# A graph layer on eight cores: one tensor of parameters, no bias matmul, and a longer warm-up

## The chip, the cores and the metric

The kernel runs on all 8 cores of one Trainium2 chip, four on each die, with no exchange between them. The time is that of the device in microseconds, for the slowest core. 168.73 us is the median of three runs before the change.

## The reference

Only the parts that cost time are kept. N = 8192 nodes, F = 128 features, everything in float32.

```python
pos = (adj > 0).astype(f32); neg = (adj < 0).astype(f32)
node = concatenate([pos @ x, neg @ x], axis=1) @ node_weight + node_bias   # node_weight 256x128
edge = (adj @ x) @ edge_weight + edge_bias                                  # edge_weight 128x128
out = layernorm(x + relu(node) + edge)
```

The adjacency matrix drawn has no negative entries; the kernel sums them up while it runs, and computes the `neg` half only if the sum shows one.

## The kernel before

Each core owns 1024 rows of the output: 2 blocks of 512 nodes (`COLS`). For each block it walks over 16 units; a unit is 4 tiles of 128 (source nodes) x 512 (own nodes), 1 MB. The 32 units (g = 0 to 31) are taken in the order of `work_order`: the first 12 alternate between the two blocks, then ten of block 0, then ten of block 1.

A tile of the adjacency matrix comes in as float32 and is split in two, since TensorE takes it at full pace only in the rounded type: ScalarE rounds it (`adj_hi`, L353), VectorE subtracts to get the rest (`adj_lo`, L425), and VectorE also makes the mask of positive entries (L418). x is split the same way (L338, L410). For each tile TensorE then runs five matmuls of 512 columns: two with the mask (L561, L562) into `mask_ps`, three with the adjacency (L572 to L574) into `edge_ps`, 20 for a unit. It waits for `mask_ready` and x ahead of the first two of each piece and for `lo_ready` ahead of the other three. Every piece has its own count on these semaphores. ScalarE also sums each unit's negative entries (L344), two units behind.

The order of the loads is written out by hand on SP's queue: x and the adjacency in the order of use, 5 units deep (`RAW_RING`). The first five units come in pieces given by `HEAD` (4 pieces for unit 0, then 2 each), so that the work can start early; the very first piece goes over ScalarE's queue (L367). From unit 5 on, a load waits until the unit five before it has been split and summed (L273). Behind unit 5's load SP issues the two weight transfers (L301, L302). x comes in pieces of 1, 3, 4 and then 8 tiles (`X_PIECES`); the third, for x's tiles 4 to 7, is needed by unit 2.

At the start VectorE zeroes a tile for the warm-up, and TensorE runs `WARM_UP` = 11 matmuls of 512 columns on it (L598), in bfloat16. POOL sets constants and issues two tiny DMAs for the two biases (L331, L332), each one row of 128. TensorE waits for them and spreads them over 128 partitions with a matmul of one row of ones by the 256 bias values (K=1, L601) into `node_out_ps[0]`. VectorE copies the result to `bias_sb` (L431) only after unit 12, in `bias_x`, where it also adds the edge bias to its rows of x (L435).

After unit 24 TensorE projects block 0 with the weights (L580), and the other engines finish that block beside the work on the next; block 1 is finished at the end.

Of the kernel before, what the change touches and what calls it, by code (L numbers as in the profile page):

```python
# [22 lines left out]
F32 = mybir.dt.float32  # L23
# [8 lines left out]
P = 128  # L32
# [7 lines left out]
EPS = 1e-5  # L40
NEG_SCALE = -(2.0 ** 64)
MIXED = 6
HEAD = [4, 2, 2, 2, 2]
NEG_LAG = 2
WARM_UP = 11
X_PIECES = [P, 3 * P, 4 * P] + [8 * P] * 7


# [13 lines left out]
BIAS_AT = 12  # L62


def adj_resnorm(nc, adj, x, w_node, b_node, w_edge, b_edge, out):
    BLOCKS, UNITS = adj.shape[0], adj.shape[1]
    F = w_edge.shape[0]
    SUBS = COLS // P
    ALL = BLOCKS * UNITS
    OWN = BLOCKS * COLS // P * F  # L70
# [6 lines left out]
    HALF = SUBS // 2  # L77
# [26 lines left out]
    with ExitStack() as stack:  # L104
        def sbuf(name, shape, dtype):
            return stack.enter_context(nc.sbuf_tensor(name, shape, dtype))
# [4 lines left out]
        def semaphore(name):  # L111
            return stack.enter_context(nc.semaphore(name))
# [15 lines left out]
        mask_support = sbuf("mask_support", [P, COLS], F32)  # L128
        edge_support = sbuf("edge_support", [P, COLS], F32)
        rest_support = sbuf("rest_support", [P, COLS], F32)  # L130
        w_node_sb = sbuf("w_node_sb", [P, 2, F], F32)
        w_edge_sb = sbuf("w_edge_sb", [P, F], F32)
        bias_row = sbuf("bias_row", [1, 2 * F], F32)
        ones_row = sbuf("ones_row", [1, P], F32)
        bias_sb = sbuf("bias_sb", [P, 2 * F], F32)
        eps_sb = sbuf("eps_sb", [P, 1], F32)
        summed = sbuf("summed", [P, SUBS, F], F32)
        normed = sbuf("normed", [P, SUBS, F], F32)
# [8 lines left out]
        node_out_ps = [psum(f"node_out_ps_{b}", [P, SUBS, F], F32) for b in range(BLOCKS)]  # L147
        edge_out_ps = [psum(f"edge_out_ps_{b}", [P, SUBS, F], F32) for b in range(BLOCKS)]

        w_pos_sb, w_neg_sb = w_node_sb[:, 0], w_node_sb[:, 1]  # L150
        b_node_sb, b_edge_sb = bias_sb[:, 0:F], bias_sb[:, F:2 * F]

        bias_ps = node_out_ps[0][:].rearrange("p s f -> p (s f)")[:, 0:2 * F]
        total_ps = mask_ps[0][0:1, 0:1]
        rest_ps = edge_ps[0]
        rest_out_ps = mask_ps[LAST][:].rearrange("p (s f) -> p s f", f=F)
# [4 lines left out]
        raw_loaded = [semaphore(f"raw_loaded_{slot}") for slot in range(RAW_RING)]  # L161
        x_head_loaded = [semaphore(f"x_head_loaded_{i}") for i in range(X_HEAD)]
        x_loaded = [semaphore(f"x_loaded_{slot}") for slot in range(X_RING)]
        weights_loaded = semaphore("weights_loaded")
        biases_loaded = semaphore("biases_loaded")
        bias_spread = semaphore("bias_spread")
        bias_copied = semaphore("bias_copied")
        constants_set = semaphore("constants_set")
        warm_set = semaphore("warm_set")
        x_hi_ready = semaphore("x_hi_ready")  # L170
# [87 lines left out]
        @block.sync  # L258
        def _(sp):
            def load_x(n):  # L260
                if n < X_HEAD:
                    sp.dma_start(x_raw(n), x_source(n)).then_inc(x_head_loaded[n], 16)
                    return
                if n - X_HEAD >= X_RING:

                    sp.wait_ge(x_lo_ready, n - X_RING + 1)
                sp.dma_start(x_raw(n), x_source(n)).then_inc(x_loaded[(n - X_HEAD) % X_RING], 16)

            def load_unit(g):
                if g >= RAW_RING:  # L270

                    sp.wait_ge(lo_ready, through(g - RAW_RING))
                    sp.wait_ge(negatives_added, g - RAW_RING + 1)  # L273
                sp.dma_start(raw[:, g % RAW_RING], adj_source(g, 0)).then_inc(raw_loaded[g % RAW_RING], 16)

            def load_in_pieces(g):
                for i, (t0, t1) in enumerate(pieces(g)):
                    if (g, i) == (0, 0):
                        continue
                    if g == 0:  # L280
                        for n in x_due(0, i):
                            load_x(n)
                    sp.dma_start(raw[:, g, cols(t0, t1)], adj_source(g, i)).then_inc(head_loaded[piece(g, i) - 1], 16)

            def store(b, s0, s1, nth):
                sp.wait_ge(normed_ready, nth)
                sp.dma_start(out[b, :, s0 * F:s1 * F], normed[:, s0:s1].rearrange("p s f -> p (s f)")).then_inc(stored, 16)

            for n in x_due(0, 0):
                load_x(n)  # L290
            for g in range(ALL):
                if g > 0:
                    for n in range(x_needed(g - 1, TILES), x_needed(g, TILES)):
                        load_x(n)
                if g < len(HEAD):
                    load_in_pieces(g)
                else:
                    load_unit(g)
                if g == RAW_RING:

                    sp.dma_start(w_node_sb[:], w_node.rearrange("(k p) f -> p k f", p=P)).then_inc(weights_loaded, 16)  # L301
                    sp.dma_start(w_edge_sb[:], w_edge).then_inc(weights_loaded, 16)  # L302
                if g == FIRST_DONE + STORE_AT:
                    store(*rounds[0], 1)
            for n in range(1, len(rounds)):
                store(*rounds[n], n + 1)


            sp.wait_ge(flag_ready, 1)
            with sp.If(sp.value_load(none_negative[0:1, 0:1]) == 0):  # L310
                for k in range(ALL):
                    g = ALL + k
                    if k >= RAW_RING:

                        sp.wait_ge(mask_ready, through(g - RAW_RING))
                    n = len(pieces(order.index((k // UNITS, k % UNITS))))
                    sp.dma_start(raw[:, g % RAW_RING].rearrange("p (n w) -> p n w", n=n),
                                 adj[k // UNITS, k % UNITS].rearrange("(n p w) -> p n w", n=n, p=P)).then_inc(
                        raw_loaded[g % RAW_RING], 16)
                for n, span in enumerate(again):  # L320
                    store(*span, len(rounds) + n + 1)
                sp.wait_ge(stored, 16 * (len(rounds) + len(again)))
            with sp.Else():
                sp.wait_ge(stored, 16 * len(rounds))

        @block.gpsimd
        def _(pool):
            pool.memset(eps_sb[:], EPS).then_inc(constants_set, 1)
            pool.memset(ones[:], 1.0).then_inc(constants_set, 1)
            pool.memset(ones_row[:], 1.0).then_inc(constants_set, 1)  # L330
            pool.dma_start(bias_row[:, 0:F], b_node.unsqueeze(0)).then_inc(biases_loaded, 16)  # L331
            pool.dma_start(bias_row[:, F:2 * F], b_edge.unsqueeze(0)).then_inc(biases_loaded, 16)  # L332

        @block.scalar
        def _(act):
# [29 lines left out]


            act.dma_start(raw[:, 0, cols(*pieces(0)[0])], adj_source(0, 0)).then_inc(head_loaded[0], 16)  # L367
            act.wait_ge(constants_set, 3)
            act.activation(std[:, 0:1], eps_sb[:], ACT.Sqrt)
            for g in range(ALL):  # L370
                if g == FIRST_DONE + EVICT_AT:
# [33 lines left out]
        def _(dve):  # L405
# [21 lines left out]

            def bias_x():

                dve.wait_ge(bias_spread, 1)  # L430
                dve.tensor_copy(bias_sb[:], bias_ps).then_inc(bias_copied, 1)  # L431
                dve.wait_ge(bias_copied, 1)
                dve.wait_ge(x_lo_ready, X_HEAD)
                rows = x_own[:].rearrange("p (s f) -> p s f", f=F)
                dve.tensor_tensor(rows, rows, b_edge_sb.unsqueeze(1).broadcast_to([P, BLOCKS * SUBS, F]),  # L435
                                  ALU.add).then_inc(x_biased, 1)
# [120 lines left out]
        def _(pe):  # L557
# [19 lines left out]
            def project(into, support, weights, s0=0, s1=SUBS):  # L577

                for s in range(s0, s1):
                    mm = pe.matmul(into[:, s], support[:, s * P:(s + 1) * P], weights, start=True, stop=True)  # L580
                return mm
# [4 lines left out]

            def project_edge(b):
                pe.wait_ge(edge_evicted, b + 1)
                project(edge_out_ps[b], edge_support, w_edge_sb[:]).then_inc(edge_projected, 1)

            def project_rest():
                pe.wait_ge(rest_evicted, 1)
                project(rest_out_ps, rest_support, w_edge_sb[:], HALF, SUBS).then_inc(rest_projected, 1)


            pe.wait_ge(warm_set, 1)
            for _ in range(WARM_UP):
                pe.matmul(mask_ps[LAST][:], warm[:, 0:P], warm[:], start=True, stop=True)  # L598
            pe.wait_ge(constants_set, 3)
            pe.wait_ge(biases_loaded, 2 * 16)  # L600
            pe.matmul(bias_ps, ones_row[:], bias_row[:], start=True, stop=True).then_inc(bias_spread, 1)  # L601
            for g in range(ALL):
                b, u = order[g]
                for i, (t0, t1) in enumerate(pieces(g)):
# [10 lines left out]
                        times_adj(edge_ps[b], g, t0, t1, first=(u, t0) == (0, 0),  # L615
                                  last=(b, u, t1) == (0, UNITS - 1, TILES)).then_inc(split_used, 1)
                if g == FIRST_DONE + PROJECT_AT:
                    pe.wait_ge(weights_loaded, 2 * 16)

                    pe.wait_ge(bias_copied, 1)  # L620
                    project_node(0)
                    project_edge(0)
            pe.wait_ge(summed_up, 1)
            pe.matmul(total_ps, neg_total[:], ones[:], start=True, stop=True).then_inc(total_ready, 1)
            project_node(LAST)
# [65 lines left out]
```

## Time and profile before

| what | us |
|---|---|
| median of three runs (lowest, highest) | 168.73 (168.56, 169.12) |
| the profiled execution | 169.26 |
| its span on the slowest core (6) | 167.5 |
| spans of cores 0 to 7 | 167.3, 164.8, 165.2, 165.7, 166.3, 163.9, 167.5, 166.8 |
| TensorE busy, core 6 | 158.4 (95%) |
| VectorE busy, core 6 | 132.8 (79%) |
| ScalarE busy, core 6 | 133.3 (80%) |
| 16 DMA engines, q1, share of the span | 71.2% |

How to read it: the span goes from the first to the last instruction of one core, and the execution's own time is 1.76 us longer than the slowest span. PE is TensorE, DVE VectorE, ACT ScalarE, SP the engine that issues most DMAs, POOL GpSimd; a "q" behind an engine's name is its queue of DMA issues. A duration in the timeline contains the latency of an instruction, so that back-to-back ones overlap; the chain counts only what each adds. "Granted clock" 1.00 is 2.4 GHz, 0.50 is 1.2 GHz.

### The profile page before, as it was taken

To read this page: it belongs to the slowest core of one execution; us is meant where nothing else is said; L and a number is where in the kernel's file an instruction comes from. 1 tells how busy PE (TensorE), PEld (TensorE's weight loads), DVE (VectorE), ACT (ScalarE), POOL (GpSimd) and SP (SyncE) were. 2 spreads that over 40 slices of the span, in tenths; PEclk is the share of its full clock that TensorE was granted. 3 is DMA by queue.
4 is the path that set the end of the run, shared out by engine and by line. 5 is a ranking of instruction groups with operands and counts; after the bars stand their busy time and mean duration, and the time that the engine had idled before them with its cause. 6 is when DMAs were issued, how large, how long until landed. Compare 5 with 4: busy or idle time off the path is not lost.

```text
span 167.5 us, 1904 instructions; the slowest of 8 cores (163.9 to 167.5 us)
## 1 busy us (share of the span) xinstructions
PE 158.4 (95%) x703; PEld 128.8 (77%) x703; DVE 132.8 (79%) x129; ACT 133.3 (80%) x121; POOL 1.6 (1%) x9
## 2 busy tenths in 40 slices
PE   7399999999999999999999999999999999999970
PEld 2168888888888888888888888888888888888850
DVE  1489998799778999989797977898777979982344
ACT  5256999999988989899898988889888099995020
POOL 3000000000000000000000000000000000000000
PEclk9957999999999999999999999999999999999997
DMA  6999999999989889897998576677676525300002
GB/s 133 220 320 344 342 365 297 254 295 339 284 323 309 284 247 344 280 274 266 286 288 286 204 264 245 235 254 250 237 243 250 184 94 184 129 0 0 0 0 72
DMA packets 7979, 38.62 MB, mean 231 GB/s; under 512 B 928, under 2 KB 1824, under 8 KB 4512
## 3 DMA queue, kind: packets, MB, share of 16 engines
q1 hardware_dynamic: 7760, 38.21, 71.2%
q10 hardware_dynamic: 144, 0.26, 0.5%
q8 instruction: 7, 0.11, 0.3%
q14 instruction: 4, 0.03, 0.2%
q0 software_dynamic: 64, 0.00, 0.0%
HBM read 37.95 MB, written 0.52 MB: 230 GB/s over the span
## 4 chain that ended last, share of the span: by engine, by line
PE 92%; DMA 4%; DVE 1%; issue 1%; POOL 1%; DVEq 0%; ACT 0%; POOLq 0%
PE mask_ps L561 18%; PE edge_ps L572 18%; PE mask_ps L562 18%; PE edge_ps L573 18%; PE edge_ps L574 18%; DMA bias_row<-b_edge 4%; PE edge_out_ps L580 1%; PE node_out_ps L580 1%; PE node_out_ps L601 1%; PE mask_ps L580 0%; DVE normed L479 0%; POOL bias_row L331 0%; DVE summed L460 0%; ACT rest_support L360 0%; DVE stats L464 0%
## 5 line engine op out<-in xcount | busy, mean ns | idle before, releaser
L425 DVE TENSOR_TENSOR adj_lo<-raw,adj_hi 128x2048 fp32r<-128x2048 f32 (+2 forms) x39 | 74.2, 1902 | 2.0 <-ACT adj_hi L353 1.9
L353 ACT ACTIVATE adj_hi<-raw 128x2048 fp32r<-128x2048 f32 (+2 forms) x39 | 62.4, 1604 | 13.8 <-PE edge_ps L574 7.8
L344 ACT ACTIVATE relu_out<-raw 128x2048 bf16<-128x2048 f32 x32 | 60.6, 1894 | 0.0
L418 DVE TENSOR_SCALAR mask<-raw 128x2048 fp32r<-128x2048 f32 (+2 forms) x39 | 40.3, 1033 | 18.2 <-PE mask_ps L562 15.6
L572 PE MATMUL edge_ps<-adj_hi,x_hi 128*128 128x512 f32 (+1 forms) x132 | 51.4, 389 | 0.0
L573 PE MATMUL edge_ps<-adj_lo,x_hi 128*128 128x512 f32 (+1 forms) x132 | 51.2, 388 | 0.0
L574 PE MATMUL edge_ps<-adj_hi,x_lo 128*128 128x512 f32 (+1 forms) x132 | 51.0, 386 | 0.0
L561 PE MATMUL mask_ps<-mask,x_hi 128*128 128x512 f32 x128 | 50.8, 397 | 0.0
L562 PE MATMUL mask_ps<-mask,x_lo 128*128 128x512 f32 x128 | 50.5, 395 | 0.0
L573 PEld LDWEIGHTS edge_ps<-adj_lo,x_hi 128*128 128x128 f32 x132 | 25.2, 191 | 5.0
L572 PEld LDWEIGHTS edge_ps<-adj_hi,x_hi 128*128 128x128 f32 x132 | 25.2, 191 | 5.0
L574 PEld LDWEIGHTS edge_ps<-adj_hi,x_lo 128*128 128x128 f32 x132 | 25.2, 191 | 5.0
L561 PEld LDWEIGHTS mask_ps<-mask,x_hi 128*128 128x128 f32 x128 | 24.4, 191 | 5.7 <-issue 0.6
L562 PEld LDWEIGHTS mask_ps<-mask,x_lo 128*128 128x128 f32 x128 | 24.5, 191 | 5.0
L410 DVE TENSOR_TENSOR x_lo<-x_stage,x_hi 128x1024 fp32r<-128x1024 f32 x7 | 8.5, 1219 | 0.0
L338 ACT ACTIVATE x_hi<-x_stage 128x1024 fp32r<-128x1024 f32 x7 | 7.3, 1044 | 0.0
L356 ACT ACTIVATE edge_support<-edge_ps 128x512 f32<-128x512 f32 x2 | 1.2, 598 | 6.5 <-PE edge_ps L574 6.5
L344 ACT ACTIVATION_READ_ACCUMULATOR relu_out<-raw 128x1 f32 x32 | 6.0, 188 | 0.0
L364 ACT ACTIVATE std<-mean_var,eps_sb 128x2 f32<-128x2 f32 (+1 forms) x3 | 0.9, 296 | 6.3 <-DVE mean_var L468 6.3
L598 PE MATMUL mask_ps<-warm 128*128 128x512 bf16 x11 | 4.3, 572 | 1.2 <-DVE warm L483 1.2
L598 PEld LDWEIGHTS mask_ps<-warm 128*128 128x128 bf16 x11 | 1.4, 139 | 3.6 <-issue 2.4
L410 DVE TENSOR_TENSOR x_lo<-x_own,x_hi 128x128 fp32r<-128x128 f32 (+2 forms) x3 | 1.5, 509 | 2.7 <-ACT x_hi L338 2.7
(38 smaller groups left out, 30.1 us busy)
## 6 DMA issues: line engine op xcount, KB each, us to landing
raw<-adj SPq DMA_DIRECT2D x27, 1024.0 KB, 6.7
raw<-adj SPq DMA_DIRECT2D x8, 512.0 KB, 11.7
x_stage<-x SPq DMA_DIRECT2D x7, 512.0 KB, 8.5
raw<-adj SPq DMA_DIRECT2D x3, 256.0 KB, 6.3
raw<-adj ACTq DMA_DIRECT2D x1, 256.0 KB, 2.9
x_own<-x SPq DMA_DIRECT2D x1, 256.0 KB, 10.1
out<-normed SPq DMA_DIRECT2D x1, 256.0 KB, 2.1
out<-normed SPq DMA_DIRECT2D x2, 128.0 KB, 1.8
```

Source lines behind the costliest of these rows:

```text
L338: act.activation(x_hi[:, slice(*x_pieces[n])], x_raw(n), ACT.Copy).then_inc(x_hi_ready, 1)
L344: act.activation(relu_out[:, g % 2], raw[:, g % RAW_RING], ACT.Relu, scale=NEG_SCALE, accum_out=neg_sums[:, g:g + 1]).then_inc(negatives_a ...
L353: act.activation(adj_hi[:, g % SPLIT_RING, span], raw[:, g % RAW_RING, span], ACT.Copy).then_inc(hi_ready, 1)
L410: dve.tensor_tensor(x_lo[:, span], x_raw(n), x_hi[:, span].bitcast(F32), ALU.subtract).then_inc(x_lo_ready, 1)
L418: dve.tensor_scalar(mask[:, g % MASK_RING, span], raw[:, g % RAW_RING, span], 0.0, None, ALU.is_gt).then_inc(mask_ready, 1)
L425: dve.tensor_tensor(adj_lo[:, g % SPLIT_RING, span], raw[:, g % RAW_RING, span], adj_hi[:, g % SPLIT_RING, span].bitcast(F32), ALU.subtrac ...
L561: pe.matmul(into[:], x_tile(x_hi, u, t), mask_unit[:, cols(t, t + 1)], start=first, stop=False)
L562: mm = pe.matmul(into[:], x_tile(x_lo, u, t), mask_unit[:, cols(t, t + 1)], start=False, stop=last)
L572: pe.matmul(into[:, rows], x_tile(x_hi, u, t), hi, start=first and t == t0, stop=False)
L573: pe.matmul(into[:, rows], x_tile(x_hi, u, t), lo, start=False, stop=False)
L574: mm = pe.matmul(into[:, rows], x_tile(x_lo, u, t), hi, start=False, stop=last and t == t1 - 1)
L598: pe.matmul(mask_ps[LAST][:], warm[:, 0:P], warm[:], start=True, stop=True)
```

## The change

The host packs the weights and both biases into one tensor `params` of 128 rows by 5 x 128 values: the two halves of the node weight, the edge weight, and the two biases, each repeated over all 128 rows. SP fetches it in one DMA at the place of the two weight transfers. The bias DMAs of POOL, the row of ones, the K=1 matmul, its PSUM region and VectorE's copy go, with their semaphores. `bias_x` and the projections wait for `params_loaded`. The warm-up has 14 matmuls for 11. Unit 1 is loaded, split and multiplied in four pieces of one tile for two of two.

```diff
-HEAD = [4, 2, 2, 2, 2]
+HEAD = [4, 4, 2, 2, 2]
-WARM_UP = 11
+WARM_UP = 14
...
-        w_node_sb = sbuf("w_node_sb", [P, 2, F], F32)
-        w_edge_sb = sbuf("w_edge_sb", [P, F], F32)
-        bias_row = sbuf("bias_row", [1, 2 * F], F32)
-        ones_row = sbuf("ones_row", [1, P], F32)
-        bias_sb = sbuf("bias_sb", [P, 2 * F], F32)
+        params_sb = sbuf("params_sb", [P, 5, F], F32)
...
-        bias_ps = node_out_ps[0][:].rearrange("p s f -> p (s f)")[:, 0:2 * F]
+        w_pos_sb, w_neg_sb, w_edge_sb, b_node_sb, b_edge_sb = (params_sb[:, n] for n in range(5))
...
                 if g == RAW_RING:
-                    sp.dma_start(w_node_sb[:], w_node.rearrange("(k p) f -> p k f", p=P)).then_inc(weights_loaded, 16)
-                    sp.dma_start(w_edge_sb[:], w_edge).then_inc(weights_loaded, 16)
+                    sp.dma_start(params_sb[:].rearrange("p n f -> p (n f)"), params).then_inc(params_loaded, 16)
...
             pool.memset(ones[:], 1.0).then_inc(constants_set, 1)
-            pool.memset(ones_row[:], 1.0).then_inc(constants_set, 1)
-            pool.dma_start(bias_row[:, 0:F], b_node.unsqueeze(0)).then_inc(biases_loaded, 16)
-            pool.dma_start(bias_row[:, F:2 * F], b_edge.unsqueeze(0)).then_inc(biases_loaded, 16)
...
-            act.wait_ge(constants_set, 3)
+            act.wait_ge(constants_set, 2)
...
             def bias_x():
-                dve.wait_ge(bias_spread, 1)
-                dve.tensor_copy(bias_sb[:], bias_ps).then_inc(bias_copied, 1)
-                dve.wait_ge(bias_copied, 1)
+                dve.wait_ge(params_loaded, 16)
...
             for _ in range(WARM_UP):
                 pe.matmul(mask_ps[LAST][:], warm[:, 0:P], warm[:], start=True, stop=True)
-            pe.wait_ge(constants_set, 3)
-            pe.wait_ge(biases_loaded, 2 * 16)
-            pe.matmul(bias_ps, ones_row[:], bias_row[:], start=True, stop=True).then_inc(bias_spread, 1)
...
                 if g == FIRST_DONE + PROJECT_AT:
-                    pe.wait_ge(weights_loaded, 2 * 16)
-                    pe.wait_ge(bias_copied, 1)
+                    pe.wait_ge(params_loaded, 16)
...
+            pe.wait_ge(constants_set, 2)
             pe.wait_ge(summed_up, 1)
```

## Rows read from the trace of the kernel before

**Rows 1.** The page's part 4, core 6: shares of the span, first by engine, then by line.

```profile
PE 92%; DMA 4%; DVE 1%; issue 1%; POOL 1%; DVEq 0%; ACT 0%; POOLq 0%
PE mask_ps L561 18%; PE edge_ps L572 18%; PE mask_ps L562 18%; PE edge_ps L573 18%; PE edge_ps L574 18%; DMA bias_row<-b_edge 4%; PE edge_out_ps L580 1%; PE node_out_ps L580 1%; PE node_out_ps L601 1%; PE mask_ps L580 0%; DVE normed L479 0%; POOL bias_row L331 0%; DVE summed L460 0%; ACT rest_support L360 0%; DVE stats L464 0%
```

**Rows 2.** The cores' spans and mean granted TensorE clocks.

```profile
core 0: 167.3 us, clock 0.972
...
core 5: 163.9 us, clock 0.997
core 6: 167.5 us, clock 0.973
```

**Rows 3.** The chain in order of time, core 6: start us, us, what.

```profile
1.94 5.94 DMA bias_row<-b_edge
8.02 1.01 PE node_out_ps L601 x2
...
9.76 0.43 PE mask_ps L562
...
15.24 0.23 PE edge_ps L574
```

**Rows 4.** Waits, core 6: engine, line, waited for: us in total, times, longest us.

```profile
PE node_out_ps L601 <- DMA bias_row<-b_edge: 2.5, 1, 2.5
...
PE mask_ps L580 <- ACT rest_support L360: 0.5, 1, 0.5
```

**Rows 5.** The chain in order of time, core 5: start us, us, what.

```profile
12.05 1.24 DVE adj_lo L425
...
13.33 0.50 PE edge_ps L572
```

**Rows 6.** Timeline, core 6: start us, us, engine, line, what [idle before it <-releaser].

```profile
1.20 4.30 PE L598 MATMUL mask_ps<-warm 128*128 128x512 bf16 x11 [1.20 <-DVE warm L483]
...
4.38 0.69 DVE L425 TENSOR_TENSOR adj_lo<-raw,adj_hi 128x512 fp32r<-128x512 f32 x1
...
7.73 0.43 DVE L418 TENSOR_SCALAR mask<-raw 128x512 fp32r<-128x512 f32 x1 [2.19 <-DMA raw<-adj]
...
9.51 0.63 ACT L353 ACTIVATE adj_hi<-raw 128x512 fp32r<-128x512 f32 x1 [0.45 <-DMA raw<-adj]
...
10.27 0.69 DVE L425 TENSOR_TENSOR adj_lo<-raw,adj_hi 128x512 fp32r<-128x512 f32 x1
...
12.86 1.06 ACT L353 ACTIVATE adj_hi<-raw 128x1024 fp32r<-128x1024 f32 x1 [0.52 <-DMA raw<-adj]
...
15.45 1.06 ACT L353 ACTIVATE adj_hi<-raw 128x1024 fp32r<-128x1024 f32 x1 [0.56 <-DMA raw<-adj]
```

**Rows 7.** Windows, core 6: busy us of PE, PEld, DVE, ACT, POOL; PEclk, DMA share, GB/s.

```profile
5.00:8.00 3.00, 0.51 (x3) 0.02 (x2) 0.81 (x3) 0.27 (x1) 0.00 (x0) 1.00 1.05 241
8.50:14.50 6.00, 6.00 (x15) 4.38 (x14) 5.29 (x9) 3.54 (x5) 0.00 (x0) 0.50 0.98 333
```

**Rows 8.** Windows, core 5, the same columns.

```profile
5.00:8.00 3.00, 2.43 (x9) 1.12 (x8) 1.88 (x4) 0.63 (x1) 0.00 (x0) 1.00 0.98 289
8.50:14.50 6.00, 5.63 (x25) 4.26 (x24) 4.93 (x8) 3.64 (x5) 0.00 (x0) 1.00 1.00 331
```

**Rows 9.** Timeline of VectorE, core 0, the first half of unit 2.

```profile
16.73 0.69 DVE L418 TENSOR_SCALAR mask<-raw 128x1024 fp32r<-128x1024 f32 x1 [1.05 <-DMA raw<-adj]
17.83 1.23 DVE L425 TENSOR_TENSOR adj_lo<-raw,adj_hi 128x1024 fp32r<-128x1024 f32 x1 [0.40 <-ACT adj_hi L353]
```

**Rows 10.** DMA issues, core 6: what, queue, count, KB each, median us to landing.

```profile
raw<-adj SPq DMA_DIRECT2D x8, 512.0 KB, 11.7
...
w_node_sb<-w_node SPq DMA_DIRECT2D x1, 128.0 KB, 6.6
```

**Rows 11.** Windows, core 6, columns as in rows 7, at 4.0 us.

```profile
4.00:4.50 0.50, 0.50 (x2) 0.15 (x1) 0.50 (x3) 0.50 (x2) 0.00 (x0) 1.00 0.00 0
```

**Rows 12.** Timeline of ScalarE, core 2, at 37 us.

```profile
37.12 1.92 ACT L353 ACTIVATE adj_hi<-raw 128x2048 fp32r<-128x2048 f32 x1 [1.55 <-DMA raw<-adj]
```

More of the change, by code:

```diff
@@ L62, with adj_resnorm @@
 BIAS_AT = 12
-def adj_resnorm(nc, adj, x, w_node, b_node, w_edge, b_edge, out):
+def adj_resnorm(nc, adj, x, params, out):
     BLOCKS, UNITS = adj.shape[0], adj.shape[1]
-    F = w_edge.shape[0]
+    F = P
     SUBS = COLS // P
@@ L148, in adj_resnorm @@
         edge_out_ps = [psum(f"edge_out_ps_{b}", [P, SUBS, F], F32) for b in range(BLOCKS)]
-        w_pos_sb, w_neg_sb = w_node_sb[:, 0], w_node_sb[:, 1]
-        b_node_sb, b_edge_sb = bias_sb[:, 0:F], bias_sb[:, F:2 * F]
-        bias_ps = node_out_ps[0][:].rearrange("p s f -> p (s f)")[:, 0:2 * F]
+        w_pos_sb, w_neg_sb, w_edge_sb, b_node_sb, b_edge_sb = (params_sb[:, n] for n in range(5))
         total_ps = mask_ps[0][0:1, 0:1]
@@ L163, in adj_resnorm @@
         x_loaded = [semaphore(f"x_loaded_{slot}") for slot in range(X_RING)]
[L164 to L167, printed above, removed]
+        params_loaded = semaphore("params_loaded")
         constants_set = semaphore("constants_set")
@@ L588, in project_edge @@
                 pe.wait_ge(edge_evicted, b + 1)
-                project(edge_out_ps[b], edge_support, w_edge_sb[:]).then_inc(edge_projected, 1)
+                project(edge_out_ps[b], edge_support, w_edge_sb).then_inc(edge_projected, 1)
             def project_rest():
                 pe.wait_ge(rest_evicted, 1)
-                project(rest_out_ps, rest_support, w_edge_sb[:], HALF, SUBS).then_inc(rest_projected, 1)
+                project(rest_out_ps, rest_support, w_edge_sb, HALF, SUBS).then_inc(rest_projected, 1)
             pe.wait_ge(warm_set, 1)
@@ L660 @@
     blocks, units = own // COLS, N // (TILES * P)
+    params = np.concatenate([
+        np.asarray(L0_gnn_node_weight).reshape(2, P, F).transpose(1, 0, 2).reshape(P, 2 * F), L0_gnn_edge_weight,
+        np.broadcast_to(L0_gnn_node_bias, (P, F)), np.broadcast_to(L0_gnn_edge_bias, (P, F))], axis=1)
     inputs = []
@@ L675 @@
             "x": np.concatenate([x_rows[:, c0:c1].reshape(-1) for c0, c1 in zip(ends[:-1], ends[1:])]),
-            "w_node": np.ascontiguousarray(L0_gnn_node_weight),
-            "b_node": np.ascontiguousarray(L0_gnn_node_bias),
-            "w_edge": np.ascontiguousarray(L0_gnn_edge_weight),
-            "b_edge": np.ascontiguousarray(L0_gnn_edge_bias),
+            "params": params,
         })
```

## The prediction

> **What bounds the kernel now.** I read the page first: TensorE has 92% of the chain that ended last, so the end is set by its stream of matmuls; one transfer, the bias's, is in the same chain with another 4% [rows 1]. Next the cores: the metric is the slowest, core 6 with 167.5 us, core 0 has 167.3, and core 5 needs only 163.9 for the same program [rows 2]. What core 5 does differently is what can be won.
>
> The chain in order of time shows the start on core 6: the bias transfer until 7.88, the K=1 matmul from 8.02 to 9.03, and only then the first real matmul; the matmul at 15.24 is the fifteenth real one, and from it on one takes 0.23 where one took 0.43 before [rows 3]. By the waits, TensorE stands 2.5 us for the bias, and later only 0.5 us, near the end [rows 4]. So nothing starves it after the start, and each microsecond won by matmul 60, the last of unit 2, is won at the end. Matmul 60 ends at 15.24 + 46 x 0.227 = 25.7 on core 6; from there to the end of the span are 141.8 us. On core 5 matmul 25 runs from 13.33 to 13.83 [rows 5], 35 more end at 21.8, and 142.1 us are left: the rest is the same on both.
>
> The timeline shows that the bias held back work that was ready: tile 0's low part is done at 4.38 + 0.69 = 5.07, eleven warm-up matmuls end at 5.50, and the real work waits until 9.03 [rows 3, 6]. The granted clock shows the second half of the loss: at 5 to 8 us TensorE works 0.51 of 3 us, and then 8.5 to 14.5 us goes at a granted 0.50, that is 1.2 GHz, with 15 matmuls in 6 us [rows 7]. Core 5 got its bias early, worked 2.43 of the same 3 us, and was granted 2.4 GHz throughout [rows 8].
>
> **The change, part by part.**
> 1. *No bias matmul, no wait for it.* Tile 0 can start when the warm-up ends and not at 9.03. Off TensorE go 1.01 us and 2.5 us of waiting [rows 3, 4].
> 2. *Warm-up of 14.* The eleven end at 5.50 with the last ones at the faster pace; three more cost 3 x 0.23 = 0.7 there, so the end is at 6.2 (3 x 0.43 = 1.3, hence 6.8, on a core whose clock rises later). Nothing is lost in that: tile 1's transfer is there only at 7.73 [rows 6], and tile 0 needs 5 x 0.227 = 1.13. The gap of TensorE shrinks from 2.5 us to about 0.9, between 7.3 and the mask of tile 1 at 8.16.
> 3. *The clock.* With that gap I expect what core 5 shows, 2.4 GHz throughout. On core 6 the fifteen slow matmuls each cost 0.20 more: 3.0 us.
> 4. *The second unit in four pieces.* VectorE pays 4 x 0.43 - 2 x 0.69 for the masks and 4 x 0.69 - 2 x 1.23 for the low parts, 0.6 us more in all, ScalarE 4 x 0.63 - 2 x 1.06 = 0.4 more [rows 6, 9]. They hide under TensorE's 4.5 us for unit 1. SP issues two more DMAs ahead of x's third piece and units 2 to 4; transfers of such halves land 11.7 us after their issue in the median, queued behind earlier data [rows 10], so an issue that is later by a microsecond is hidden. What it gives: on core 5 a matmul waits for a low part of two tiles, which ends at 13.28 [rows 5]; with single tiles it would have the first about 0.6 us earlier. I take +0.3 to -0.3 for the whole, and 0 in the sum, since the transfers and not the splitting release unit 2.
> 5. *One tensor of parameters.* One DMA of 320 KB where two of 192 KB were, behind the same unit; the weights land 6.6 us after the issue [rows 10], which follows unit 5's (after unit 2, about 20 us), and the users come after unit 12 (the bias into x, some 9 + 12 x 4.5 = 63 us) and unit 24. Even doubled the landing is covered by 30 us; without that cover VectorE would stand at unit 12 and with it the masks. 128 KB more at the 331 GB/s of core 5's start [rows 8] is 0.4 us of the DMA engines; unit 6 comes behind it, with several us to spare. VectorE's copy of the bias falls away at unit 12, where it waits for TensorE anyway: 0. ScalarE waits for two memsets and not three, all over long before its first data: 0.
>
> *The sum on core 6*, replayed with the transfers where they landed: tile 0 from 6.2 to 7.3; tile 1 masks from 8.2, low part at 9.08, done 9.8; tiles 2 and 3 done at 10.9 and 12.0 (tile 3's low part ends at 10.27 + 0.69 = 10.96). Unit 1 then goes at TensorE's pace of 1.13 a tile, 12.0 to 16.6, as its last piece lands by 12.86 and is split 2 us later. Unit 2's first half lands at 15.45 [rows 6]: mask 16.2, high part 15.45 + 1.06 = 16.5, low part 1.23 after, 17.8, so the adjacency matmuls start at 17.8 and matmul 60 ends at 21.4: 4.3 us earlier than 25.7, a span of 163.3.
>
> *On core 0* the transfers bind more: unit 2's first half is there at 16.73, its low part ends at 17.83 + 1.23 = 19.06 [rows 9]. Behind it stand 6 matmuls, then 4 and 6 of the second half: 16 x 0.227 = 3.6, so matmul 60 ends at 22.7, and with some 0.05 us from each release to the next start 22.9. 142.0 us later is 164.9, and this core is now the slowest. What is late next is thus the first half of unit 2.
>
> The slowest span falls from 167.5 to 164.9, by 2.6 us. The profiled execution took 169.26 us, 1.76 beyond its span, and lies 0.3% above the median of 168.73; I take the gain off the median: 166.1.
>
> *A rule against it.* Row first: on core 0 TensorE would, in the replay, stand 1.5 us before unit 2 and 0.7 inside it, and core 6's clock was seen to fall after a gap of 2.5 us [rows 4, 7]. The Trainium skill, "TensorE: Matmul & The Clock Gate", section on oscillation, says that waits for DMA between bursts of matmuls can drop the clock again. By it, the gaps that the change moves behind the warm-up could fetch back the half clock; by core 5's row they do not, though core 5's gaps were smaller. This is rival A.
>
> **Rivals.**
> *A, the clock falls once more on a late core.* For: the fall after the gap on core 6; gaps remain on core 0. Against: core 5 with 5.63 of 6 us busy never fell [rows 8]. Price: half of core 6's slow stretch, 7 to 8 matmuls x 0.20 = 1.5: slowest span 166.4, time 167.6.
> *B, slower.* The same fall, on the core with the latest transfers, lasting as long as on core 6 [rows 7] and coming twice: 2 x 3.0 = 6 us, of which some 2.5 hide behind missing data: 164.9 + 3.5 = 168.4, time 169.6. It turns to a loss once unhidden slow matmuls cost over 2.6 us, 13 of them.
> *C, the transfers start earlier.* On core 6 the DMA engines stand idle from 4.0 to 4.5 us [rows 11], while tile 1's transfer, which lands at 7.73 [rows 6], is out, and POOL's small bias transfers are in flight there [rows 3]. If these cause the hole, it closes, all landings move up by 0.5 to 0.8, and so does core 0's matmul 60: 165.4. Against: ordinary queues may start with such a hole too.
> *D, transfers are the new bound further on.* Core 2, early as it was, had ScalarE wait 1.55 us for a unit at 37 us [rows 12]; its TensorE was still fed. A TensorE 1 to 3 us earlier could wait there. Price 0.3 to 1: 166.4 to 167.1. Or 2 KB rows in unit 1 land later by 0.3 to 0.5: the same figures.
> *E, it doesn't do what it says:* the wait for the bias is only replaced by one for tile 1's data, and the clock falls as before on every core. The first real matmuls then win 5 x 0.43 = 2.1 us at most and the next ones wait for the feed; with the low clock as long as now, the slowest span is 167.5 - 1.0, time 167.7.
>
> **How the numbers follow.** Forecast 0.56 (166.1, own range 165.5 to 166.8), A 0.14, D 0.12, C 0.10, E 0.04, B 0.04. The range of 165.2 to 167.7 leaves out B, the low end of C and the high ends of A and E. A measurement of this kernel tells 0.3% (0.5 us) from no change. Faster: all but B and a part of A and E, whose high ends reach 168.2: 0.90; same 0.06; slower 0.04.
>
> **What would show it.** Right: on every core the warm-up runs into real matmuls by 7.5 us, the clock stays at 2.4 GHz once risen, TensorE's waits name raw or adj_lo with 1 to 3 us in all, none after 20 us, and spans lie within 163 to 165. The low clock at 8 to 15 on any core speaks for A or B; landings of tile 1 before 6 us on most cores for C; TensorE waits past 30 us for D. The prediction is wrong if the first real matmul comes early on all cores and the slowest span still exceeds 166.5.

## The result and the profile after

The changed kernel takes 166.76 us in the median of 20 runs, where the kernel before takes 168.81 us in the median of 20. The ratio is 0.9892, with a 95% interval of 0.9871 to 0.9913: faster by 1.1%, some 1.8 us of the median before; the two medians lie 2.05 us apart. The forecast was 166.1, with 165.2 to 167.7 as its range. Executions more than 1.5% above the fastest of the same kernel, or with one die over 1% longer at a lower clock, are left out of the ratios: of the changed kernel's 20 it is one, of 168.70 us, and "undisturbed" means the other 19.

| | before | after |
|---|---|---|
| the profiled execution, us | 169.26 | 167.57 |
| slowest core, us | 167.5 (core 6) | 165.8 (core 7) |
| median of the eight spans, us | 166.0 | 164.05 |
| fastest core, us | 163.9 | 163.6 |
| lowest mean granted clock of a core | 0.972 | 0.992 |

The cores after, which answer to [rows 2]; they now lie close together, but for core 7:

```profile
core 0: 164.1 us, clock 0.993
core 1: 164.5 us, clock 0.992
core 2: 163.6 us, clock 0.995
core 3: 163.7 us, clock 0.998
...
core 6: 164.2 us, clock 0.997
core 7: 165.8 us, clock 0.995
```

The start of core 6 after, by windows (us of the stretch; busy us of PE, PEld, DVE, ACT, POOL; granted clock, DMA share, GB/s). It answers to [rows 7] and [rows 11]:

```profile
4.00:4.50 0.50, 0.50 (x2) 0.15 (x1) 0.50 (x3) 0.50 (x2) 0.00 (x0) 1.00 0.65 41
5.00:8.00 3.00, 2.97 (x11) 1.50 (x9) 0.92 (x3) 0.27 (x1) 0.00 (x0) 1.00 0.92 172
8.50:14.50 6.00, 5.86 (x26) 4.51 (x26) 6.00 (x13) 4.22 (x7) 0.00 (x0) 1.00 1.05 338
```

TensorE works 2.97 of the 3 us from 5 to 8, where it worked 0.51, and the granted clock from 8.5 to 14.5 us is 1.00 with 26 matmuls, where it was 0.50 with 15. VectorE is busy for all 6.00 us of that stretch. The row at 4.0 us shows that the hole in the transfers is still there, 41 GB/s, though POOL issues none (over the eight cores it is 0 to 118 GB/s in this half microsecond, and was 0 to 126 before).

The timeline of core 2 shows the handover from the warm-up to real work (start us, us, engine, line, what):

```profile
1.19 4.94 PE L583 MATMUL mask_ps<-warm 128*128 128x512 bf16 x14 [1.19 <-DVE warm L468]
...
5.78 0.58 PE L546 MATMUL mask_ps<-mask,x_hi 128*128 128x512 f32 x1
...
6.20 0.40 PE L547 MATMUL mask_ps<-mask,x_lo 128*128 128x512 f32 x1
...
7.26 0.43 DVE L405 TENSOR_SCALAR mask<-raw 128x512 fp32r<-128x512 f32 x1 [1.91 <-DMA raw<-adj]
...
7.84 0.47 PE L546 MATMUL mask_ps<-mask,x_hi 128*128 128x512 f32 x1 [0.55 <-DVE mask L405]
...
17.59 0.50 PE L557 MATMUL edge_ps<-adj_hi,x_hi 128*128 128x512 f32 x1 [0.18 <-DVE adj_lo L412]
```

The warm-up ends at 1.19 + 4.94 = 6.13, tile 0's matmuls start at 5.78 in the record and go at a pace of 0.23, and the next tile has to wait 0.55 us for its mask: its transfer is there at 7.26, as late as before. At 17.59 stands the matmul that had to wait for unit 2's low part, by 0.18 us.

All eight cores show the same start. Their real matmuls begin between 5.75 and 6.78 us. Behind the first one the pace is 0.23 us per matmul wherever TensorE doesn't wait, so the clock column isn't all that speaks for the full clock. Unit 2's first half lands at 14.9 to 15.7 us, and matmul 60 ends between 21.2 and 22.0, where it ended between 21.8 and 25.7 before.

Core 7, the slowest, has one more wait. First its waits of TensorE (engine and line, what it waited for: us, times, longest):

```profile
PE edge_ps L557 <- DVE adj_lo L412: 0.8, 1, 0.8
PE mask_ps L565 <- ACT rest_support L347: 0.5, 1, 0.5
```

And its chain in order of time up to the wait at 37 to 38 us (start us, us, engine, line or transfer):

```profile
24.74 9.22 DMA raw<-adj
...
33.98 1.94 ACT adj_hi L340
...
35.94 2.30 DVE adj_lo L412
...
38.29 0.50 PE edge_ps L557
```

A unit (unit 6) is issued at 24.74 and lands 9.2 us later, at 34.0, where it lands at 31.2 to 32.3 on the other seven cores, and TensorE's matmul starts at 38.29. The windows of this core show what that costs:

```profile
34.00:36.00 2.00, 2.00 (x10) 1.63 (x9) 1.27 (x2) 2.00 (x2) 0.00 (x0) 1.00 1.01 342
36.00:38.00 2.00, 1.53 (x7) 0.94 (x5) 2.00 (x1) 2.00 (x3) 0.00 (x0) 1.00 1.06 305
38.00:40.00 2.00, 1.71 (x7) 1.42 (x8) 1.73 (x3) 2.00 (x2) 0.00 (x0) 1.00 1.02 307
```

TensorE works 1.53 and 1.71 of 2 us there, which is 0.76 us of standing. Counted by starts it is more, since a matmul's record contains its latency: the matmul ahead starts at 37.14, so 1.15 us lie between two starts that are 0.23 apart otherwise. The gap begins in a stretch in which the DMA engines' share is 1.06: they were full, with 305 GB/s.

### The profile page after: what moved, and what is told of

Read it like the earlier page. It is cut to its first block, busy times and chain, and to the rows that moved or that the text cites. A ratio compares the mean times of both kernels' runs of the same rounds, so it can differ in the third digit from the quotient of the medians.

```text
span 165.8 us, 1911 instructions; the slowest of 8 cores (163.6 to 165.8 us)
## 1 busy us (share of the span) xinstructions
PE 157.6 (95%) x704; PEld 126.7 (76%) x704; DVE 132.9 (80%) x132; ACT 133.4 (80%) x123; POOL 0.3 (0%) x6
## 4 chain that ended last, share of the span: by engine, by line
PE 73%; DMA 13%; SPq 5%; DVE 3%; issue 2%; ACT 2%; DVEq 0%
PE edge_ps L557 14%; PE edge_ps L559 14%; PE edge_ps L558 14%; PE mask_ps L546 14%; PE mask_ps L547 14%; DMA x_stage<-x 8%; DMA raw<-adj 6%; SPq L274 4%; DVE adj_lo L412 1%; PE edge_out_ps L565 1%; PE node_out_ps L565 1%; ACT adj_hi L340 1%; SPq L253 1%; ACT relu_out L331 0%; PE mask_ps L565 0%
## 5 line engine op out<-in xcount | busy, mean ns | idle before, releaser
L340 ACT ACTIVATE adj_hi<-raw 128x2048 fp32r<-128x2048 f32 (+2 forms) x41 | 62.9, 1537 | 10.3 <-DMA raw<-adj 6.8
L558 PE MATMUL edge_ps<-adj_lo,x_hi 128*128 128x512 f32 (+1 forms) x132 | 50.5, 383 | 0.0
L547 PE MATMUL mask_ps<-mask,x_lo 128*128 128x512 f32 x128 | 49.8, 389 | 0.0
L547 PEld LDWEIGHTS mask_ps<-mask,x_lo 128*128 128x128 f32 x128 | 24.0, 188 | 5.0
L583 PE MATMUL mask_ps<-warm 128*128 128x512 bf16 x14 | 6.1, 627 | 1.2 <-DVE warm L468 1.2
L583 PEld LDWEIGHTS mask_ps<-warm 128*128 128x128 bf16 x14 | 1.9, 142 | 4.5 <-issue 3.4
```

What stands on the lines that cost most here:

```text
L340: act.activation(adj_hi[:, g % SPLIT_RING, span], raw[:, g % RAW_RING, span], ACT.Copy).then_inc(hi_ready, 1)
L547: mm = pe.matmul(into[:], x_tile(x_lo, u, t), mask_unit[:, cols(t, t + 1)], start=False, stop=last)
L558: pe.matmul(into[:, rows], x_tile(x_hi, u, t), lo, start=False, stop=False)
```

## Experiments

Each ratio is to the kernel before on the same chip, with its 95% interval; medians of different chips differ, so the ratios are what compares. The first four ran on one chip, the next four on a second, the last four on a third; each kernel has 4 to 12 executions.

| kernel | median us | ratio | interval |
|---|---|---|---|
| bias part alone | 166.87 | 0.9846 | 0.9817 to 0.9875 |
| warm-up of 17 alone | 166.96 | 0.9854 | 0.9825 to 0.9884 |
| changed, unit 1 in two pieces | 167.08 | 0.9871 | 0.9827 to 0.9916 |
| changed, warm-up of 11 | 167.12 | 0.9868 | 0.9838 to 0.9898 |
| changed, a wait with a gap | 170.16 | 1.0073 | 1.0047 to 1.0099 |
| changed, the same wait, gap filled | 167.64 | 0.9946 | 0.9913 to 0.998 |
| changed, unit 1 not loaded | 165.98 | 0.9832 | 0.9793 to 0.9871 |
| changed, parameters behind unit 8 | 167.27 | 0.9892 | 0.9866 to 0.9917 |
| changed, again | 167.5 | 0.9914 | 0.9884 to 0.9943 |
| changed, unit 2 in four pieces | 169.86 | 1.0041 | 1.0015 to 1.0067 |
| changed, sum one unit behind | 167.27 | 0.9907 | 0.9877 to 0.9936 |
| changed, warm-up of 4 | 168.15 | 0.9935 | 0.9911 to 0.996 |

### Which part brings it

**The bias part alone**, the changed kernel with the other two parts undone:

```diff
-HEAD = [4, 4, 2, 2, 2]
-WARM_UP = 14
+HEAD = [4, 2, 2, 2, 2]
+WARM_UP = 11
```

> The changed kernel with the warm-up of 11 and unit 1 in two pieces as before, so only the bias part (and its parameter tensor) is left of the change. My theory: the bias wait was the root of both losses (the idle gap and the fall of the clock), so this part alone brings nearly all: 166.7 to 167.0 us where the whole change gives 166.7 and the kernel before 168.8; the granted clock stays at 1.00 from its rise on at nearly every core, and cores whose clock did not rise in the warm-up lose up to 1 us. Rival: the longer warm-up is what holds the clock; then this kernel shows 0.50 at 8 to 12 us on several cores and stands at 167.8 or above.

166.87 us, the ratio 0.9846: all of the gain. In its profile the granted clock rises between 4.3 and 6.4 us on the eight cores and stays at 1.00.

**The warm-up alone**, on the kernel before, bias wait, K=1 matmul and POOL's transfers kept:

```diff
-WARM_UP = 11
+WARM_UP = 17
```

> The kernel before with 17 warm-up matmuls for 11 and nothing else: the bias wait and the K=1 matmul stay, but the warm-up fills most of the gap ahead of them (it ends between 6.8 and 8.4 us). Theory: the clock is the larger half of the gain, 3 us on core 6, and the wait itself hid behind the data of tile 1; so the clock stays at 1.00, the slowest span falls to 165 to 165.6 and the time to 166.9 to 167.4. Rival: the wait for the bias is what costs; then real work still starts at 8 to 9 us and the time stays at 168.0 or above.

166.96 us, 0.9854: all of the gain as well, from one number. The rival expectation of 168.0 or above is refuted. Core 7 of this kernel, by its timeline:

```profile
1.20 5.33 PE L598 MATMUL mask_ps<-warm 128*128 128x512 bf16 x17 [1.20 <-DVE warm L483]
7.41 0.67 PE L601 MATMUL node_out_ps<-bias_row,ones_row 1*128 1x256 f32 x2 [0.88 <-DMA bias_row<-b_edge]
8.00 0.50 PE L561 MATMUL mask_ps<-mask,x_hi 128*128 128x512 f32 x1
```

The bias still holds TensorE for 0.88 us and its matmul follows, so that the first real matmul starts at 8.00 and not at 5.8 or 6.8. That costs nothing that shows in the time: on the eight cores matmul 60 ends between 21.8 and 23.3 us. The longer warm-up and the bias part are thus alternatives. Each does the one thing that matters, which is to leave no long gap behind the warm-up; their gains don't add.

**Unit 1 in two pieces** and **a warm-up of 11**, each undone alone:

> The changed kernel with unit 1 in two pieces for four. Theory: the pieces are worth nothing beyond noise, since unit 2's transfers release matmul 60 either way: 166.5 to 166.9 us, with a TensorE wait of some 0.3 to 0.5 us for unit 1's low part on most cores at 12 to 14 us in place of some wait at 17 us. Rival one: four pieces help by 0.3 us or more (this kernel at 167.0 or above). Rival two: the four pieces' 2 KB rows and VectorE's 0.6 us hurt, and this kernel is at 166.4 or below.

> The changed kernel with a warm-up of 11 for 14. Theory: three warm-up matmuls matter only on a core whose clock has not risen by the end of the warm-up (core 7 in the profile before, whose clock rose at 14 us): time 166.7 to 167.1, with most cores like the changed kernel's and one in eight of them 0.5 to 1.5 us longer with 0.43 us per matmul in unit 0. Rival: the warm-up of 14 delays tile 0 for nothing, then this one is faster by 0.2 us.

0.9871 and 0.9868; the intervals of all four kernels overlap, and neither part has a worth that can be measured. With two pieces core 6 of the profile waits 0.4 us for a low part, as expected, and 0.9 for masks. One thing expected of the warm-up of 11 was not met: a core whose clock rises late. In this profile all eight rose between 3.9 and 6.8 us.

### What the clock costs

**A wait with a gap**: the changed kernel, free of biases, holds TensorE behind 11 warm-up matmuls until tile 1 is split.

```diff
-WARM_UP = 14
+WARM_UP = 11
...
+            pe.wait_ge(lo_ready, 2)
             for g in range(ALL):
```

> The changed kernel with a warm-up of 11 and one wait added behind it: TensorE starts tile 0 only when tile 1's low part is ready (about 9 us). No bias, no K=1 matmul, no transfer of POOL. Theory (the gap lowers the clock, and the clock is what cost): granted 0.50 at some stretch of 8 to 15 us on most cores, slowest span 167 to 168, time 168.5 to 169.5, as the kernel before. Rival (the bias transfer or its matmul cost by themselves, or starting at 9 us costs by itself): clock stays at 1.00; then the time is at most 167.2, since at full clock TensorE catches up with the data by unit 2.

**The same wait, filled**: the line stays, and `WARM_UP = 22`.

> The same wait for tile 1's low part, but with 22 warm-up matmuls, which end between 7.3 and 9 us and leave hardly a gap. Theory: real work starts as late as with the wait alone, but the clock stays at 1.00 from its rise on; the slowest span is 164.7 to 165.3, the time 166.6 to 167.2, so that the difference to the kernel with the gap, 1.8 to 2.4 us, is the price of the clock alone. Rival: a late start costs its 2 to 3 us whatever the clock: 168.5 or above.

170.16 and 167.64 us on the same chip. Core 7 of the kernel with the gap, windows from 5 to 8 and from 9.5 to 15.5 us (columns as above):

```profile
5.00:8.00 3.00, 0.90 (x3) 0.15 (x1) 0.59 (x2) 0.00 (x0) 0.00 (x0) 1.00 0.84 255
9.50:15.50 6.00, 5.63 (x13) 4.51 (x14) 6.00 (x14) 3.86 (x7) 0.00 (x0) 0.50 1.02 312
```

The same core and windows of the kernel with the gap filled:

```profile
5.00:8.00 3.00, 3.00 (x11) 1.22 (x10) 1.23 (x3) 0.70 (x2) 0.00 (x0) 1.00 0.91 246
9.50:15.50 6.00, 6.00 (x28) 4.92 (x27) 6.00 (x13) 3.70 (x6) 0.00 (x0) 1.00 1.04 313
```

Real work starts at 9.87 on one and 9.24 on the other, so both are late. With the gap TensorE works 0.90 of 3 us and is then granted 0.50, with 13 matmuls in 6 us; filled, it is granted 1.00 and does 28. The kernels differ by 2.5 us in the medians and by 2.1 in the ratios, about the 1.8 to 2.4 expected. I read that as the price of the clock: over the eight cores the starts hardly differ, 7.8 to 9.9 us with the gap and 8.1 to 9.2 filled. On core 7 the spans are 168.7 and 165.3, and 0.6 of these 3.4 us can be its later start. The late start, filled, costs 0.4 us by the medians and 0.9 by the ratios beside the parameters-behind-unit-8 kernel of the same chip (167.27), where real work starts at 6.49 on core 7; the two intervals touch, so no more than "small" is shown. The bias's wait and K=1 matmul cost nothing in the kernel with the warm-up of 17. So it was the gap that did it, and the gap lowered the clock in all eight cores of this profile, without a bias or a K=1 matmul.

**A warm-up of 4** in the changed kernel:

> The changed kernel with 4 warm-up matmuls for 14. Theory: the clock is not risen when tile 0 starts at 5 us and the gap between tiles 0 and 1 keeps it down longer on some cores; the cores lose 0.20 us for each matmul at 0.43, but one whose clock rises by 9 us catches up with the data by unit 2. So the typical core ends 0.3 us later and the slowest of eight 1 to 2 us later than in the changed kernel: 167.7 to 168.7. Rival: with the bias wait gone the warm-up is of no use, and the time is the changed kernel's within 0.3 us.

168.15 us where the changed kernel beside it has 167.5. That lies in the range of the theory, but the ratios are 0.9935 and 0.9914 and their intervals overlap, so a cost of the short warm-up isn't shown clear of noise. On core 1, the slowest of its profile, 11 matmuls lie in the 4.5 us from 8.5 on, and 22 in the 4.5 us from 13.5 on.

```profile
8.50:13.00 4.50, 4.50 (x11) 3.37 (x12) 3.77 (x8) 2.64 (x5) 0.00 (x0) 1.00 1.01 299
13.50:18.00 4.50, 4.50 (x22) 3.69 (x21) 3.41 (x7) 2.13 (x3) 0.00 (x0) 1.00 1.00 321
```

The clock column shows 1.00 in both rows. It is the pace that tells the first one from the second: half as many matmuls in the same busy time is the 1.2 GHz level, which the record of the clock doesn't show here. Core 7 before the change is another such case: 1.00 in the column from 8.5 to 14.5 us, with 16 matmuls in 6 us. The core with the short warm-up ends at 166.4 where the other seven end at 164.2 to 164.9, and the slowest core of the changed kernel's own profile on this chip ends at 165.1. About 1 us of the difference is there by matmul 60, which ends at 23.3 on this core and at 21.7 to 22.5 on the others; the rest comes later, with a wait of 0.4 us at 39 us among it.

### What bounds it now

**Unit 1 not loaded.** POOL fills the four pieces with ones, and 1 MB less goes ahead of unit 2; unit 1's values are left out of the result.

```diff
+                if g == 1:
+                    pass
-                if g < len(HEAD):
+                elif g < len(HEAD):
                     load_in_pieces(g)
...
+            for i, (t0, t1) in enumerate(pieces(1)):
+                pool.memset(raw[:, 1, cols(t0, t1)], 1.0).then_inc(head_loaded[piece(1, i) - 1], 16)
```

> The changed kernel without the load of unit 1: POOL fills its four pieces with ones, and all later transfers move up by 1 MB, about 3.2 us. This leaves out unit 1's values, nothing else. Theory: what bounds the changed kernel at the start is the transfers up to unit 2, some 2 us above what TensorE needs; so waits for unit 2 vanish, matmul 60 ends at 19.8 to 21, the slowest span is 163.0 to 164.0, the time 164.8 to 165.8. Rival: VectorE's and ScalarE's splitting bound it, then it stays at 166.3 or above.

165.98 us in the median of four executions, 1.3 us less than its neighbour on the chip with 167.27, and 1.0 by the ratios, whose intervals just touch. The spans of the profile are 162.7 to 163.8, as expected, the time a little above the 165.8. Windows of core 7 (columns as above):

```profile
8.00:10.00 2.00, 1.27 (x5) 0.78 (x5) 1.74 (x4) 1.91 (x4) 0.00 (x0) 1.00 1.23 274
10.00:15.00 5.00, 5.00 (x23) 4.13 (x22) 5.00 (x12) 3.61 (x6) 0.00 (x0) 1.00 0.94 305
15.00:20.00 5.00, 5.00 (x23) 4.13 (x22) 5.00 (x8) 4.91 (x6) 0.00 (x0) 1.00 1.04 344
```

TensorE stands only before 10 us, and VectorE is busy in full from 10 to 20. So the transfers do bind the start, but only by 1.0 to 1.3 us. Behind them VectorE has no idle time left in these 10 us while TensorE has none either, so I take it that VectorE's splitting would bind next; that wasn't tried. The prediction had named one of the two.

**Parameters behind unit 8** (`PARAMS_AT = 8` for the place of the transfer):

> The changed kernel with its parameter transfer issued behind unit 8 and not behind unit 5. Theory: on core 7 in the profile after, TensorE stood 1.5 us for unit 6, which landed 9.2 us after its issue, directly behind the 320 KB of parameters; without them unit 6 lands 0.5 to 1 us earlier, the waits at 36 to 40 us vanish on most cores, the slowest of eight is 0.1 to 0.4 us shorter: 166.3 to 166.7 beside 166.8 to 167.0 of the changed kernel. Rival: unit 6 is late by the load on all eight cores' transfers, and moving 320 KB changes nothing (166.7 to 167.1).

0.9892, the ratio of the changed kernel itself. The theory that the 128 KB more ahead of unit 6 make it late finds no support: within the interval, where its transfer stands doesn't matter. In its profile the slowest core, at 166.0, lost its time elsewhere, with a wait of 1.7 us for tile 1's mask.

**The sum of negatives one unit behind**, so that loads are issued earlier:

```diff
-NEG_LAG = 2
+NEG_LAG = 1
```

> The changed kernel with ScalarE's sum of negatives one unit behind and not two, so that the loads of units 5, 6 and on are issued about 4 us earlier. Theory: the DMA engines are full until 42 us on the late core, so an earlier issue brings unit 6 forward by less than 1 us, while the sum of unit 0 now stands ahead of unit 2's rounding and costs all cores up to 0.6 us at 15 us: within 0.5 us of the changed kernel, on either side. Rival: issue time and not bandwidth sets unit 6's landing; then no TensorE wait past 30 us is left on any core and the slowest span comes down to 164.3 or less, 0.5 us faster.

0.9907 beside 0.9914. The issues of core 6 by the timeline of SP's queue; a row with x2 holds two issues, and its start is the first one's:

```profile
16.96 0.33 SPq L265 DMA_DIRECT2D raw<-adj  x1
...
20.73 5.07 SPq L265 DMA_DIRECT2D raw<-adj  x2
```

and in the changed kernel:

```profile
19.86 0.33 SPq L265 DMA_DIRECT2D raw<-adj  x1
...
24.59 0.33 SPq L265 DMA_DIRECT2D raw<-adj  x1
```

Unit 5 goes out 2.9 us earlier and unit 6 by 3.9. Unit 6 lands no earlier for it: at 31.9 to 34.1 us over the eight cores with the early issue, at 32.2 to 33.6 in the changed kernel on the same chip. And the end is not brought forward: ScalarE's sum now stands at 14.88 ahead of unit 2's rounding, and TensorE waits 1.4 us for that low part. First ScalarE's timeline on this core:

```profile
14.88 1.90 ACT L331 ACTIVATE relu_out<-raw 128x2048 bf16<-128x2048 f32 x1
...
16.78 1.99 ACT L340 ACTIVATE adj_hi<-raw 128x1024 fp32r<-128x1024 f32 x2
```

Then the row of its waits:

```profile
PE edge_ps L557 <- DVE adj_lo L412: 1.4, 1, 1.4
```

The issue time is thus not what makes unit 6 late, which leaves the load on the transfers as the reading; that was not tried by itself.

Core 1 of this profile shows something else, ahead of anything that this edit touches. It waits 2.0 us for tile 1's mask, behind tile 0, and then its clock falls (timeline, then windows):

```profile
8.88 0.47 PE L546 MATMUL mask_ps<-mask,x_hi 128*128 128x512 f32 x1 [1.99 <-DVE mask L405]
...
11.00:14.00 3.00, 3.00 (x8) 2.33 (x8) 3.00 (x7) 1.94 (x4) 0.00 (x0) 0.50 1.07 339
```

The core ends at 165.8. Up to this wait the program is the changed kernel's, so the new start can lose the clock too, when tile 1 comes late. The length of the wait alone doesn't decide it: waits of 1.7 us at the same place, in the kernels with the warm-up of 11 and with the parameters behind unit 8, left the clock at 1.00, and one of 1.5 us, on core 6 of the next kernel, was followed by a fall.

**Unit 2 in four pieces**, and **the changed kernel again** as its measure:

```diff
-HEAD = [4, 4, 2, 2, 2]
+HEAD = [4, 4, 4, 2, 2]
```

> The changed kernel with unit 2 in four pieces too. Theory: TensorE's waits of 0.2 to 0.7 us at 17 us are for the low part of unit 2's first two tiles; with single tiles they end some 0.3 us earlier on most cores, but a core whose later transfers are late gains nothing, so the slowest span and the time stay within 0.3 us of the changed kernel's. Rival: VectorE's 0.6 us more in unit 2 delays unit 3 and the time rises by 0.3 us or more.

> The changed kernel itself, as the measure for the three beside it on one chip. Expected: ratio to the kernel before 0.987 to 0.991, the slowest span 164.5 to 165.5, the clock at 1.00 from its rise on at every core.

1.0041 and 0.9914. Both my expectations for the first were wrong, the rival in its cause: it is 2.4 us slower than its neighbour (2.1 by the ratios), and takes all of the gain back. In 9 of the 10 executions behind the ratio one to four cores are at 166.4 to 168.4, with a mean granted clock of 0.979 to 0.992; the others are mostly at 164 to 165, at 0.984 to 0.999. The profile is of the longest execution of all, 171.91 us, which isn't among those ten, with core 6 at 169.8, core 7 at 166.9 and the others at 163.9 to 165.0. Core 6, windows:

```profile
8.00:9.00 1.00, 0.86 (x4) 0.39 (x4) 0.93 (x2) 0.60 (x1) 0.00 (x0) 1.00 2.44 301
9.00:10.00 1.00, 1.00 (x6) 0.73 (x5) 0.94 (x2) 0.63 (x2) 0.00 (x0) 1.00 0.47 139
11.00:11.50 0.50, 0.50 (x4) 0.41 (x3) 0.00 (x0) 0.00 (x0) 0.00 (x0) 1.00 0.51 119
11.50:12.00 0.50, 0.42 (x2) 0.00 (x0) 0.00 (x0) 0.00 (x0) 0.00 (x0) 1.00 0.73 242
12.00:13.00 1.00, 0.00 (x0) 0.00 (x0) 0.13 (x1) 0.13 (x1) 0.00 (x0) 1.00 1.01 379
13.00:13.50 0.50, 0.06 (x1) 0.09 (x1) 0.30 (x1) 0.50 (x1) 0.00 (x0) 1.00 1.04 397
14.00:15.00 1.00, 0.87 (x4) 0.57 (x4) 1.00 (x3) 0.94 (x3) 0.00 (x0) 0.86 1.05 404
15.00:16.00 1.00, 1.00 (x4) 0.81 (x3) 1.00 (x3) 0.87 (x2) 0.00 (x0) 0.50 1.05 412
```

From 9 to 11.5 us the transfers run at 119 to 184 GB/s, after a stretch whose share of 2.44 stands for packets that took very long, up to 3.6 us in the trace's records; unit 1's first piece lands at 12.8, where the other cores but 7 have it by 10.3. On core 7 it lands at 12.9; share and rate look ordinary there (0.94 and 236 GB/s from 9 to 10 us), but two packets took 4.1 and 3.1 us. TensorE runs dry at 11.9, stands until 13.4, and after that stand the granted clock is 0.86 and then 0.50, with 4 matmuls in each us. This is the mechanism of rival A, in another kernel. How much of each core's loss is the late data and how much the clock wasn't told apart, and that the executions behind the ratio lose by the same path is read from their clocks and spans alone. Why this kernel has such cores in nearly every execution, with 2 KB rows in three units and not in two, stays open.

## Why the prediction was right, and where not

- *The bias wait and the clock* (steps 1 and 3). Confirmed in direction and in what the trace of every core shows: the clock stays at 1.00 after its rise. The two experiments with the added wait put 2.1 to 2.5 us on the clock and 0.4 to 0.9 on a late start. The prediction had counted both, though its own sum hid the wait behind the data of tile 1.
- *The sum.* It gave 164.9 for the slowest span: matmul 60 ends at 22.9 on the core whose unit 2 comes latest, and 142.0 us are left. In the 19 undisturbed runs of the changed kernel the median of the slowest span is 164.9 too, but the agreement is in part luck, as two misses go against each other. In the profile after, matmul 60 ends at 22.0 at the latest, since no core's unit 2 was as late as core 0's before (15.7 for 16.73). And what is left behind it is 142.0 to 142.7 us on seven cores and 144.3 on core 7. On the slowest core of the repetition the two terms are 21.9 and 143.2, which makes 165.1. "The rest is the same" held on all eight cores before, with 141.8 to 142.1; it no longer holds once the start is short, as TensorE then waits a little for later units as well.
- *The step that missed* is the one from there to the time: "I take the gain off the median". The gain was 167.5 - 164.9, but the 167.5 belonged to an execution of 169.26, 0.3% above the median, and its slowest core was the reason or part of it, which wasn't settled. The new span doesn't inherit that: 164.9 + 1.8 us around the span is 166.7, and 166.76 was measured. So 0.5 of the 0.7 us between forecast and result, and of the gain of 2.6 against some 2.0, is a term that was counted twice.
- *The pieces and the warm-up of 14* (steps 2 and 4): 0 was taken, and nothing measurable was found. *The parameters* (step 5): 0, and moving them changes nothing. They land 7.6 to 9.0 us after their issue, for 6.6 expected, and nobody waits for them.
- *Rival A*, the clock falling again, had a chance of 0.14 and did not come in the changed kernel's profile. It exists: with unit 2 in four pieces two cores showed it, and with the sum one unit behind one core, behind tile 0 where the start is the changed kernel's own. One execution of the changed kernel, the one of 168.70 us, has core 1 at 166.9 with a mean clock of 0.978, which looks like it, though there is no trace of it; in the other 19 no core's mean is below 0.988. *Rival C* falls: tile 1's first transfer lands at 6.6 to 7.7 us as before, and the hole at 4 us is there without POOL's transfers. *Rival D* came on core 7, with 1.5 us beside the other cores, and sets the slowest span of that profile. Three of the forecast's signs did not come: "none after 20 us" for the waits and "within 163 to 165" for the spans fail on this core, and where 1 to 3 us of waits for raw or adj_lo were expected, each core waits only 0 to 1.0 us for masks and low parts.
- *Rival E* had it that the bias wait is replaced by one for tile 1's data. That is what happened, 0.3 to 0.8 us of it on five cores and none on three, but without the fall of the clock that E hung on it.

## What to carry to other kernels

On a chip whose slowest core counts, find what makes one core slow in the profile before, and work out the new slowest core by itself; add what lies around the span, and don't subtract a gain from a median that had another slowest core. A wait behind a warm-up should be priced by what it does to the clock and not by its length: here 0.9 us of waiting behind a longer warm-up was free, and the low clock behind a longer gap cost 2.1 to 2.5. Before packing inputs or removing a matmul to close such a gap, try the one number that fills it: six more warm-up matmuls brought the whole gain.

## What I had not expected of the hardware

Packets of some cores' transfers can be held for microseconds in the first 15 us. In the profile of unit 2 in four pieces the share of 2.44 on core 6 at 8 us, with 0.47 and 139 GB/s in the next microsecond, goes with landings of that core that are 2.5 us late at unit 1's first piece and still about 1 us late at unit 2's last, and the clock fell after it. The same kernel's core 0 had a share of 0.90 and 283 GB/s in that microsecond and ended at 163.9 us.

The Trainium skill, "TensorE: Matmul & The Clock Gate", on oscillation, says that waits for transfers between bursts of matmuls can drop the clock. This case's traces agree four times over: before the change behind the warm-up (waits of 1.3 to 2.5 us), with the added wait (2.3 to 4.0 us), behind tile 0 on core 1 with the sum one unit behind (2.0 us), and on core 6 above in the middle of the stream (1.5 us).
